# ScalarE in place of VectorE for the edge one-hots of a three-layer graph network

**Profiler page.** How to read it: one execution, slowest core, us unless ns; L and a number is a source line. 1 busy time by engine, 2 the same in 40 slices (tenths; PEclk the granted TensorE clock), 3 DMA queues, 4 the chain that set the end, 5 groups by cost and what they waited for, 6 DMA issues and landing times. The chain is left out here.

```text
span 18429.0 us, 358727 instructions
## 1 busy us (share of the span) xinstructions
PE 11660.1 (63%) x104679; PEld 9758.6 (53%) x104679; DVE 8232.3 (45%) x16136; ACT 1581.9 (9%) x5062; POOL 12902.5 (70%) x12542
## 2 busy tenths in 40 slices
PE   2326656656566666666577777777666666666698
PEld 1216555555555555555455555555544544455497
DVE  6624433333444444444466666666621111111198
ACT  0000000000000000000000000000022222222200
POOL 3767777776777777777477777777657777777700
PEclk5557776676656666666677777777767676666799
DMA  3333333333222222222422222222223333333354
GB/s 70 51 78 97 83 76 77 77 77 70 63 61 62 62 62 62 62 62 62 116 59 59 60 59 59 60 59 59 58 70 83 83 83 83 83 83 83 81 142 120
DMA packets 2236344, 1362.40 MB, mean 74 GB/s; under 512 B 1453939, under 2 KB 2032452, under 8 KB 2233638
## 3 DMA queue, kind: packets, MB, share of 16 engines
q1 hardware_dynamic: 1718909, 912.64, 19.2%
q0 software_dynamic: 403680, 430.74, 12.1%
q10 hardware_dynamic: 113668, 17.99, 0.6%
HBM read 1163.65 MB, written 199.34 MB: 74 GB/s over the span
## 5 line engine op out<-in xcount | busy, mean ns | idle before, releaser
L874 POOL DMA_INDIRECT rows<-h_table,idx_ring x8600 | 9074.0, 1055 | 2875.5 <-issue 2532.2
L896 PE MATMUL ps<-xn,rows 128*64 128x96 f32 x37500 | 2890.5, 323 | 4187.7 <-DMA rows<-h_table,idx_ring 4187.3
L896 PEld LDWEIGHTS ps<-xn,rows 128*64 128x64 f32 x37500 | 2440.8, 188 | 4454.9 <-issue 3487.6
L1162 POOL DMA_INDIRECT bucketed<-xn,slot_ring x3125 | 3031.0, 970 | 1133.2 <-issue 915.9
L1021 DVE TENSOR_TENSOR loc_or_attr<-ps,norm 128x480 f32<-128x480 f32 x1875 | 1232.2, 657 | 5430.8 <-PE ps L896 5181.6
L905 PE MATMUL ps<-wpair,loc_or_attr 128*60 128x64 f32 x30000 | 3120.3, 286 | 1.3 <-ACT nodes_sb L979 1.2
L905 PEld LDWEIGHTS ps<-wpair,loc_or_attr 128*60 128x60 f32 x30000 | 3037.3, 197 | 2.0 <-issue 1.7
L1009 DVE TENSOR_TENSOR xn<-iota,key 128x960 f32<-128x960 f32 x1875 | 2150.0, 1147 | 10.2 <-PEq L296 9.7
L1289 DVE TENSOR_TENSOR xn<-ps,rows 128x320 f32<-128x320 f32 x625 | 307.2, 491 | 3265.6 <-PE ps L1208 3241.9
L1177 PE MATMUL ps<-ident,loc_or_attr 128*128 128x128 f32 x1875 | 441.4, 360 | 1445.9 <-DMA loc_or_attr<-in_edge_attr_dram 1445.9
L1177 PEld LDWEIGHTS ps<-ident,loc_or_attr 128*128 128x128 f32 x1875 | 228.1, 163 | 1992.4 <-issue 1992.4
(11 more groups left out here) (211 smaller groups left out, 10453.0 us busy)
## 6 DMA issues: line engine op xcount, KB each, us to landing
norm<-norms_table SPq DMA_DIRECT2D x3750, 120.0 KB
rows<-h_table,idx_ring POOLq DMA_INDIRECT x9375
loc_or_attr<-bucketed SPq DMA_DIRECT2D x726, 162.5 KB, 2.2
loc_or_attr<-in_edge_attr_dram SPq DMA_DIRECT2D x625, 160.0 KB
xn<-in_dst_dram SPq DMA_DIRECT2D x625, 96.0 KB
bucketed<-xn,slot_ring POOLq DMA_INDIRECT x3125
xn<-in_dst_dram SPq DMA_DIRECT2D x625, 64.0 KB
idx_ring<-idx SPq DMA_DIRECT2D x1720, 2.5 KB
```

Source lines behind the costliest of these rows:

```text
L874: nc.gpsimd.indirect_dma_start(out=rows[:, s, c, :], out_offset=None, in_=htab, in_offset=bass.IndirectOffsetOnAxis(ap=idx_ring[:, s, c:c ...
L896: ins = nc.tensor.matmul(ps[h * D:(h + 1) * D, at:at + HALF], rows[:, s, c, :], hot[:, s, c, h * HALF:(h + 1) * HALF], start=True, stop=True)
L1162: nc.gpsimd.indirect_dma_start(out=bucketed, in_=msgs[:, s, c, :], in_offset=None, out_offset=bass.IndirectOffsetOnAxis(ap=slot_ring[:, s, ...
```

**Timings so far.**

| what | value |
|---|---|
| time, median of 3 runs | 18416.69 us (18415.8 to 18439.77) |
| time of the profiled execution | 18430.85 us |
| its span, first to last instruction | 18429.0 us |
| POOL busy | 12902.5 us, 70% of the span |
| PE busy (matmul / weight load) | 11660.1 / 9758.6 us |
| DVE busy | 8232.3 us, 45% |
| ACT busy | 1581.9 us, 9% |
| mean granted TensorE clock | 0.693 of full speed |

**Computes.**

```
xW = einsum('nd,rdh->rnh', x, Wr)
m = xW[et, src]
norm = 1.0 / maximum(counts, 1.0)
m = m * norm[seg][:, None]
agg = segment_sum(m, dst, num_segments=N)
x = agg + x @ Wroot + b          # relu between the layers
```

**Patch.**

`make_hot` moves from VectorE's list to ScalarE's. There it is made in two steps, with |number - key| first and then the larger of 0 and one less that distance, which is 1 at distance 0 and 0 at any whole distance from 1 up. The first step is five activations (Abs) of 128 x 192, one a chunk, since the key enters as the bias, one number a partition; the second is one activation (Relu) of 128 x 960 in place. A semaphore `hot_begun` stands between the two. The place in the order is the same as on VectorE: ahead of the rest of the slot's work, for the group two later, with the first two groups ahead of the loop.

```diff
+        hot_begun = psem("hot_begun")
         hot_ready = psem("hot_ready")
...
                 @block.scalar
                 def _(act):
+                    def make_hot(i, s):
+
+                        n = i * SLOTS + s
+                        at_least(act, sums_made, n - SLOTS + 1)
+                        nc.scalar.sem_inc(act_go, 1)
+                        for c in range(C):
+                            ins = nc.scalar.activation(hot[:, s, c, :], iota[:, 1:2 * HALF + 1], ACT.Abs,
+                                                       bias=key[:, bass.ds(i * (SLOTS * C) + s * C + c, 1)], scale=-1.0)
+                        ins.then_inc(hot_begun, 1)
+                        act.wait_ge(hot_begun, n + 1)
+                        nc.scalar.sem_inc(act_go, 1)
+                        nc.scalar.activation(hot[:, s].rearrange("p c k -> p (c k)"), hot[:, s].rearrange("p c k -> p (c k)"),
+                                             ACT.Relu, bias=ones[:, 0:1], scale=-1.0).then_inc(hot_ready, 1)
...
                             if rank:
                                 keep_begun(i, s, first)
+                            if not (last and s + 2 >= SLOTS):
+                                make_hot(*step(i, s, 2))
                             if not (first and s < 2):
                                 keep_nodes(*step(i, s, -2))
...
+                    for s in range(2):
+                        make_hot(0, s)
                     rounds_of_five(body)(act)
...
                 @block.vector
                 def _(dve):
-                    def make_hot(i, s):
-
-                        n = i * SLOTS + s
-                        at_least(dve, sums_made, n - SLOTS + 1)
-                        nc.vector.tensor_tensor(
-                            hot[:, s], iota[:, 1:2 * HALF + 1].unsqueeze(1).to_broadcast([P, C, 2 * HALF]),
-                            key[:, columns(i, s)].unsqueeze(2).to_broadcast([P, C, 2 * HALF]), ALU.is_equal
-                        ).then_inc(hot_ready, 1)
-
...
-                            if not (last and s + 2 >= SLOTS):
-                                make_hot(*step(i, s, 2))
                             if not (first and s < 1) and rank:
                                 take_ranks(*step(i, s, -1))
...
-                    for s in range(2):
-                        make_hot(0, s)
```

**Outcome.** Faster: a run takes 3.5% less time than it did.

The changed kernel takes 17780.09 us (median of 4 runs, 17775.24 to 17782.5), the one before 18422.07 (18415.8 to 18439.77): the ratio is 0.965, with a 95% interval of 0.9633 to 0.9666. Forecast were 17700 us and a range of 17560 to 17970. The span of the profiled execution falls from 18429.0 to 17773.4 us, by 656.

The account below looks back on a forecast made before the run. POOL's issuing of gathers was taken as the bound. Savings of 254 + 187 + 277 = 718 us from 18430.85 leave 17713, less 14 for the runs' median: 17699, rounded to 17700 us, range 17560 to 17970.

Parts of the forecast that it names:

- What bounds the kernel: All layers: POOL issues gathers without a gap, 0.305 us between two transfers; a change counts by its effect on that.
- Whose the excess is: Gathers' time over 944 ns, together 953 us, comes from VectorE instructions reading two SBUF operands, which hold gathers until they end.
- First layer, 254 us: First layer's gathers: all 254 us of excess go, as no other two-input SBUF instruction is left on VectorE there.
- Second layer, 187 us net: Second layer's gathers: 262 us go with the one-hot, L1045 then costs 75 us.
- the random phase: Gathers start every 1.249 us; at random phase an instruction of length d costs POOL (d - 0.12)^2 / (2 x 1.249).
- Third layer, 277 us net: Third layer's gathers: of 437 us excess, the one-hot's 264 go, and L1045 and L1063 keep 160 in place of 173.
- the 0.12 us: A held gather gets on about 0.12 us before the one-hot ends; the formula subtracts this from the instruction's length.
- ScalarE's length: ScalarE's one-hot: Abs 417 ns, Relu 1077 ns, 2.8 to 3.2 us in all, 3.5 at most, hidden behind POOL's slots.
- ScalarE doesn't hold the gathers: Denies the slower rival: ScalarE's SBUF reads hold POOL at 0.55 us a slot, about 18740 us; chance 0.04.
- The stalls were taken over: Rival: L1045 and L1063 fall into step with gathers, 344 us in the second layer; 18150 us, chance 0.09.
- No change: Rival: the long gathers have another cause and the time stays at 18417 us; chance 0.03.
- ScalarE as the bound: Rival: ScalarE needs over 6.25 us a slot in later layers; lost only in the first 30 iterations, 17766 us.

Follow-up runs that it names:

- the one with the slower ScalarE: Five spare Abs put ahead of each ScalarE one-hot, against the changed kernel; 17914.3 us, ratio 0.9737 to the kernel before.
- the spare comparison: Unread 128 x 960 comparison with two SBUF operands put back on VectorE in the changed kernel; 18399.46 us, ratio 0.9997 to the kernel before.

**Why the prediction was right.**

*What bounds the kernel.* Right: POOL's gathers with their pause of 0.305 us set the time before and after, and every run but the one with the slower ScalarE follows the gathers' mean length.

*Whose the excess is.* Right, and shown from both sides: the one-hots' share goes when their second operand leaves SBUF and comes back with a spare instruction that does nothing else.

*First layer, 254 us.* Measured 254. That all of the excess would go was read from the rows and is right; that the formula's 264 us explained it was luck (see the third layer).

*Second layer, 187 us net.* Measured 166. L1045 was to keep 75 us by the random phase and keeps 3125 x 31 = 97.

*Third layer, 277 us net.* Measured 243. L1045 and L1063 were to keep 160 us and keep 3075 x 63 = 194. These two terms, 21 and 34 us too large, make most of the 62 us by which the sum of 718 exceeds the 656 us of the spans. The mechanism was right; what was mis-sized is the random-phase formula, in two ways.

The first is the 0.12 us. The prediction took them off the instruction's length, as if only gathers were held that start beside it. They move the stretch in which a gather is caught, and for the one-hot and the places' product they don't shorten it. So the places' product was put at 0.11 x 615 = 68 us, and it costs 107 before the change and 109 after; 44 of the 109 come from 75 gathers that start up to 0.11 us ahead of it. With its whole length the formula gives 625 x 0.653^2 / 2.498 = 107. For the one-hot the whole length gives 625 x 1.147^2 / 2.498 = 329 us, and 254 are measured: its phase isn't random, and the two errors cancelled. The fit that was good enough to use was luck, and the split of today's 437 us into 264 and 173 was right all the same (262 and 177 by the count).

The second is the phase of the buckets' comparison. In the second layer it holds a gather in 376 of 625 slots, where a random phase with 0.55 us of 1.249 would give 275. In the third it costs 70 us before the change, 88 after, and 44 with the one-hot on VectorE behind PSUM, from the same instruction of the same length. When VectorE starts it depends on what stands ahead of it in its list, and POOL's gathers come back to VectorE through the sums. That this sets the phase is argued; no run shifted the comparison alone.

*ScalarE's length.* An Abs was put at 417 ns and a Relu at 1077, and they take 442 and 1095; the whole one-hot 3.05 us, within 2.8 to 3.2. With the copy of 0.2 us behind it, that leaves 0.5 us a slot in the thinnest stretch (3.75 us), and over 2 us in the later layers.

*The rivals.* ScalarE doesn't hold the gathers: the first layer's mean is 944 ns and its longest gather takes 982, with ScalarE's one-hots beside every slot. The stalls were taken over in small part: the buckets' comparison goes from 2 us to 98 in the second layer, where the rival had 344. TensorE's matmuls of the sums wait 1565 times for the rows, 3522 us, and 54 times for ScalarE's one-hots, 141 us, which doesn't show in POOL's idle times. No change is refuted by the spare comparison, and ScalarE as the bound is a matter of the first 30 iterations alone, even with 1.7 us more a slot.

*The rule of the Trainium skill* (SBUF — State Buffer, "Who interferes with whom") that two SBUF inputs on VectorE contend with a GpSimd instruction that reads SBUF agrees with the runs: one of the operands moved to PSUM took the 1052 ns to 944. Its inference that a tensor_tensor doesn't hold descriptor generation up doesn't fit indirect transfers here, and the measurement decides.

**What to carry to other kernels.**

Where GpSimd issues indirect transfers without a gap, look at the spread of one transfer's issue time, not at the engines' busy shares: the median against the mean gives what is to be had, and the VectorE instruction that is under way just after a long one starts, here 0.12 us after, is what holds it. An instruction of VectorE with two SBUF operands can be moved to ScalarE or given one operand in PSUM, with much the same gain; the second costs no other engine anything. A short instruction costs less than in proportion to its length, but not nothing: the two of 0.65 to 0.67 us kept some 100 us a layer each here, and what one costs changes when another comes or goes.

**What the runs showed of the hardware.**

A gather's issue is held if a VectorE instruction with two SBUF operands is under way some 0.12 us after the gather's start, and then until that one's end: a gather that starts 0.10 us ahead of a one-hot takes 2.07 us in place of 0.94. One begun 0.57 us ahead isn't lengthened. For the buckets' comparison the stretch begins later, with gathers that start 0.045 us behind it; why is open. An instruction 56% as long costs a third as much where it stands alone. A comparison of 128 x 960 takes 1146 ns with an operand in PSUM and 1147 with both in SBUF, so the way round costs VectorE nothing. ScalarE's activations of 960 columns from SBUF to SBUF leave the gathers at 944 ns.
